# Layer norms whose sums come from the residual copies and whose squares come from ScalarE, with more PSUM banks in the first and last stage and a new instruction order

## The chip, the cores and the metric

The kernel runs on one core of one Trainium2 chip. The metric is the device time of one execution in microseconds (us). The kernel before was timed three times: 4452.18, 4466.68 and 4469.84 us, median 4466.68 us.

## The reference

Sixteen sequences of 512 tokens with 256 features go through six residual sublayers; each one begins with a layer norm of the residual stream `x`. All is float32.

```python
def _layernorm(x, axis=-1, eps=1e-05):
    m = jnp.mean(x, axis=axis, keepdims=True)
    v = jnp.var(x, axis=axis, keepdims=True)
    return (x - m) / jnp.sqrt(v + eps)

# ffn: fp4 quantisation of the rows, gate/up to 704, silu, fp4 again, down to 256
# mamba (L0_attn): in-projection to 2 x 512, conv of 4 taps, dt/B/C, then a scan over time:
h = jnp.exp(dt_t[..., None] * A) * h + (dt_t * x_t)[..., None] * B_t[:, None, :]   # 512 x 16 states
y = jnp.einsum('bds,bs->bd', h, C_t)
# attention (L1_attn): 16 heads of 16, ALiBi, causal softmax;  lora (L1_ffn): dense 256 -> 256 plus 8 gated rank-8 parts

x = x + 0.5 * ffn(_layernorm(x), ...)       # "front"
x = x + mamba(_layernorm(x), ...)           # "head" and "scan"
x = x + 0.5 * ffn(_layernorm(x), ...)       # "back"
x = x + 0.5 * lora(_layernorm(x), ...)      # "lora", first
x = x + attention(_layernorm(x), ...)       # "attention"
x = x + 0.5 * lora(_layernorm(x), ...)      # "lora", second
```

## The kernel before

The residual of a sequence stays in SBUF (`xx`, 128 partitions x 4 tiles of 256 features), with up to five sequences in flight. On each engine the instructions of five threads (feed-forward and head, scan, lora and attention, the norms ahead of them, the lower half of the feed-forward) are woven into one fixed order by the digits of the strings `ORDER`; digit 5 on TensorE is a "keeper", a matmul with zeros that changes nothing. Every dependence between engines is a semaphore wait. A norm is four `bn_stats` and four `bn_aggr` on VectorE (L1580 to L1593), four tiny operations on GpSimd (`rstd`: -mean, variance + eps, power -1/2, bias), and four ScalarE passes that write the normalised `hat`. Each sublayer's result is copied from PSUM to `xx` by ScalarE, in two copies of 512 columns (L1014, L1030, L1094) or four of 256 (L945). The feed-forward takes turns on two PSUM banks (`MB`), the attention scores on two others (`PG`, `PU`), while the scan's operands `u` have two tiles of two banks each.

Of the kernel before, what the change touches and what calls it, by code (L numbers as in the profile page):

```python
# [54 lines left out]
class Steps:  # L55
# [12 lines left out]
    def after(self, run, name):  # L68
# [8 lines left out]
        "00000000000000111000001111000000000000000000111001101111111111111111111111011101100000000000000100000000110000000000010110001111"  # L77
        "11111111111111111111111111111000000000000010101000111000100000000000000011100011221122222222222221212222222222222222111111111222"
        "22121122222222222212211222222222222122112222221110011000000000000100001111100000000000000001001121001101111111112211222222222222"
        "22222222122212222222111222222222222222222221112222222222222211122222211100110000000000010000110111000000001000000001001100112110"  # L80
        "11111112211222222222222222222222222222222112221222112222222222222211222222222222221122222211111011000000000000100000111110000000"
        "00000000000110011211011111112211222222222222222222222222222111222122211122211222222222222221122222222222222112222221110011000000"
        "00000100000111110000000000000000101011020110111111122112222222222222222222222222222112211222111222122222222222222122222222222221"
        "21112222221110011000000000000100010111100000000000000000101110201101111111221111222222222222222222222222222222112221112222222222"
        "22222221122211222222222221122222211100110000000010000011000111000000000000000010011102011011111112211222222222221122222222222222"
        "22211221111222122222222222221222211122222222222222111222112220000000000000010101001110000000010000000000111001121101111122111122"
        "22222222222222222222222222221122211122222222222222222111222222222222221122212221110110000000000000100010111100000000000000000010"
        "01112110111111122112222222222222222222222222222221111222222111222222222222221122222222222222111122222211111000000000000001110000"
        "11110000000020000000000110001111122111112222222222222222112222222222222211112222221112222222222222211112222222222222211222222011"
        "10110000000011111100000000111200000000000000000010011011111112211222211222222222222222222222222221111122211222112222222222222211"  # L90
        "22222222222222111222222110000000000000011010001110000000000000000001111200110111111122112222222222222222222222222222221122211111"
        "22222222222222222112222221212222222112222221110110000000001000000001111100000000000000001101201110011111112211222222222222222221"
        "22222222222221112222222222222122222221122222222222222112221222111111110000200000000010000101111000000000000000010011120201122222"
        "22222222222222222222222221122211222112222222222222211222222222222221122212221111111111121111122222222222222222222222222222222222"
        "222222222222222222222222222222222222222222222222222222222222222222222222222222222222222222222222222222222222222",
    "POOL":
        "33330000333333331111110111011110110111333313333111111111111133331111101101110110113333110333310111101101111122221111333312222111"
        "10111011011102121223313302222101333311010112222122221111111122222222333311111110102221211010111333310313330222212222011101122221"
        "22221111111122223333112212211101101102222101133331133330102222122221011011222222221111111122221122223333111101110122221011101113"
        "33333330221221022221111001112222222211111111222222221333311110110122221101101113333033332222101212221011011222221222111111112222"  # L100
        "22223333111111101022221101011333313333101022221222210111011122222222111111112222222233331111101122220110110111133331010221221122"
        "22013133310112222111222211112222333311222121110101222210101113333110110222222221033131310112222122221111111122223331312222101101"
        "12222011101113333113333022220122221101110112222122221111111122222222333311122212101101110111013332222310102222111303331101122212"
        "22221111111122222222333311111101222201110110111333313333101022221122221101101122221222211111222222223313131111012222101110101133"
        "33102222102221332331101101121222122221111111222222221333131111122221101011010113333222202222110110122220222211111112222111112222"
        "22233323111111122220222211110112222012222111011112222112222111111222211133332222222200222222220022222222222222222222222222222222",
    "ACT":
        "33333000000000440400044040004404444333333003300000000300000000000001001110101110000111100011110001101144400011110411411400011110"
        "44411011441111411333311003303301111000111010011113001001000011111100000000001010111110111330330011113111100004111140400011114400"
        "11114004404111144400110133013300001111034333400411101044400011114031141140441111400001101100001111022220220000000002000210021111"  # L110
        "12001111002222223333202032212211100011110002202222111144004001411140040041111404111144411001100201333311100002424220042202220224"
        "21111324333002242202222022142141132041111444000020111100022222222202222220222211212100000022020211101022000020222222212121011011"
        "11123333222220022111100230021111202111000104411001140044222204202021211122042420411114242242200211011030333000401114333310040041"
        "12411004022222222222222022222422402222111144434110011002001101100222222222220222222221220111020202002001110102200022002122211121"
        "12111001203333021111200302222021102211000111104420401101104242001412110044222204222224242211141002333302111010222233330000440040"
        "01421141220220242222220211122220222422312420224411411400002011110002222222220222222222222111210222111102200000002111001200022222"
        "20020111011102101113332300222221011022103000111124044200011211204400112222412210204222111412202422212211144400003303333331110001"
        "01411142400010224221114222422002222210212221021224324220241111444000010112100002222222222202222222121021210020202020011110220000"
        "22002222122212111111012100333322202211221100320001111000240111241004020414111220422002222041212141220422221144221140000033330001"
        "11104333324001111400444002022111122222222222202242222141021122432444000111021000111102202222222220222222221022110100020022021112"  # L120
        "21000002002022221222111112011110033323222221130021210001112100022111102440041110104222242200421111200442204222442114110020333030"
        "11222311333000044004111100244222112212200224122200224222222242221201113444111140000200011110022222222202222222221121212020002020"
        "02012112100022000022222212111011201111023333022222002231111002011121000240211114004222202240141112400022204111142240222222144111"
        "40000110113333000041114100401111042411110242202220222222202242222224333324201212114441111000020001111022212112202212022222222022"
        "00200200220320200022010022110122221120201111202233332222203220111100211011200021112140400410110142422200422020241041112222444241"
        "00211103303223022111100004400411110204421220204221221201222042242222232323302421212114441111000200011110222202222222022222220112"
        "21120000020200211211002200000220122220322211102101111120033330022202211110002204234111142000204121114004222202202411141222220411"
        "11442222242001111003303333330001014114200411110042224222224200202222111102322422422240222111144400001112100001111022222222222222"
# [122 lines left out]
def build(nc, a, out):  # L251
    with ExitStack() as ctx:
# [72 lines left out]
        class Ffn:  # L325
# [30 lines left out]
            def bank(self, use):  # L356
                return self.banks[self.uses.index(use) % len(self.banks)]
# [374 lines left out]
        def _(eng):  # L732
# [23 lines left out]
            def lead(w, n, norm, q):  # L756
                yield from rstd(norm, q)
# [1104 lines left out]
```

## Time and profile before

| | before |
|---|---|
| median of 3 runs | 4466.68 us |
| profiled execution, its own time | 4467.98 us |
| its span in the trace | 4466.2 us |
| TensorE busy (without weight loads) | 3996.4 us, 89% |
| VectorE busy | 3880.8 us, 87% |
| ScalarE busy | 2371.0 us, 53% |
| GpSimd busy | 1726.5 us, 39% |
| DMA queue q1, share of 16 engines | 71.9% |
| mean granted TensorE clock | 0.962 of full speed |

The span is cut by the profile into 40 equal slices of 111.7 us; the busy shares of VectorE stand at 9 or 8 tenths from slice 3 on and fall to 6, 2 and 2 tenths in the last three slices, where only the last sequence's lora and attention are left. The share of an engine is an average over stages; keepers count as busy TensorE.

### The profile page before, as it was taken

To read this page: it belongs to the slowest core of one execution; us is meant where nothing else is said; L and a number is where in the kernel's file an instruction comes from. 1 tells how busy PE (TensorE), PEld (TensorE's weight loads), DVE (VectorE), ACT (ScalarE), POOL (GpSimd) and SP (SyncE) were. 2 spreads that over 40 slices of the span, in tenths; PEclk is the share of its full clock that TensorE was granted. 3 is DMA by queue.
4 is the path that set the end of the run, shared out by engine and by line. 5 is a ranking of instruction groups with operands and counts; after the bars stand their busy time and mean duration, and the time that the engine had idled before them with its cause. 6 is when DMAs were issued, how large, how long until landed. Compare 5 with 4: busy or idle time off the path is not lost.

```text
span 4466.2 us, 55876 instructions
## 1 busy us (share of the span) xinstructions
PE 3996.4 (89%) x19107; PEld 2067.6 (46%) x19107; DVE 3880.8 (87%) x5708; ACT 2371.0 (53%) x4341; POOL 1726.5 (39%) x1293
## 2 busy tenths in 40 slices
PE   5878889999999999998989999899989999989998
PEld 3333444444545444454544445454544445444453
DVE  7698989898999989999898999899898989988622
ACT  2444455655555565655556565646556555555333
POOL 1154534343434434444343434444443434434200
PEclk9988999998999999999999999999999989999998
DMA  2698788867788877886887787797787678778301
GB/s 62 154 213 199 170 202 171 199 148 182 182 167 200 177 194 164 195 190 158 196 179 187 168 201 171 168 224 159 191 186 183 166 180 192 157 195 177 84 27 29
DMA packets 241440, 753.51 MB, mean 169 GB/s; under 512 B 37650, under 2 KB 132659, under 8 KB 171524
## 3 DMA queue, kind: packets, MB, share of 16 engines
q1 hardware_dynamic: 241156, 749.95, 71.9%
q8 instruction: 151, 2.47, 0.3%
q14 instruction: 133, 1.09, 0.1%
HBM read 647.30 MB, written 101.71 MB: 168 GB/s over the span
## 4 chain that ended last, share of the span: by engine, by line
PE 41%; DVE 33%; DMA 9%; ACT 8%; issue 6%; SPq 2%; POOL 1%; DVEq 0%; ACTq 0%; POOLq 0%
DVE state L1723 9%; PE m L1207 6%; DVE mt L1800 5%; PE m L1234 4%; DVE u L1718 4%; DMA decay<-dt_scratch 3%; PE pd L1433 3%; DMA state<-dtx_scratch 3%; PE y L1296 3%; PE y L1308 2%; DVE front L1657 2%; PE pg L1411 2%; PE pu L1411 1%; ACT decay L1008 1%; PE m L1264 1%
## 5 line engine op out<-in xcount | busy, mean ns | idle before, releaser
L787 POOL TENSOR_TENSOR state<-state,bc 128x1024 f32<-128x1024 f32 x512 | 1266.1, 2473 | 1305.5 <-DVE u L1718 1304.3
L1723 DVE TENSOR_TENSOR_SCAN state<-decay,u 128x1024 f32<-128x1024 f32 x512 | 1166.2, 2278 | 6.2 <-ACT decay L1008 0.9
L1207 PE MATMUL m<-w_gu,hats_m 128*128 128x480 f32 (+1 forms) x1536 | 716.4, 587 | 74.7 <-DVE front L1632 46.7
L1008 ACT ACTIVATE decay<-decay,a_neg 128x511 f32<-128x511 f32 x1024 | 672.7, 713 | 176.1 <-DMA decay<-dt_scratch 175.3
L1718 DVE TENSOR_TENSOR u<-state,bc 128x1024 f32<-128x1024 f32 x512 | 642.5, 1255 | 34.7 <-DMA state<-dtx_scratch 25.9
L1207 PEld LDWEIGHTS m<-w_gu,hats_m 128*128 128x128 f32 x1536 | 270.2, 194 | 356.1 <-issue 161.7
L1154 PE MATMUL y<-minus,zero 128*128 128x512 bf16 x1549 | 414.3, 391 | 2.1 <-ACT vec L862 2.1
L1234 PE MATMUL m<-w_dn,front 128*128 128x256 f32 x1536 | 385.4, 392 | 18.3 <-ACT front L941 17.7
L768 POOL TENSOR_TENSOR front<-front,hsc_m 128x704 f32<-128x704 f32 x128 | 195.9, 1530 | 511.5 <-DVE front L1537 500.5
L1296 PE MATMUL y<-state,sel 128*32 128x512 f32 x2048 | 285.8, 633 | 56.4 <-POOL state L787 56.1
L1234 PEld LDWEIGHTS m<-w_dn,front 128*128 128x128 f32 x1536 | 282.0, 193 | 102.7 <-ACT front L941 51.7
L918 ACT ACTIVATE front<-m 128x240 f32<-128x240 f32 (+1 forms) x384 | 134.1, 360 | 316.1 <-PE m L1207 291.8
L1249 PE MATMUL m<-hats_m,w_in 128*128 128x512 f32 x512 | 251.3, 611 | 25.8 <-DVE front L1657 7.1
L1078 ACT ACTIVATE shared<-pg 128x512 f32<-128x512 f32 (+1 forms) x384 | 215.0, 560 | 101.6 <-PE pg L1414 99.3
L1800 DVE TENSOR_REDUCE mt<-pu 128x1 f32<-128x384 f32 (+3 forms) x368 | 234.3, 637 | 21.2 <-PE pu L1414 16.9
L1154 PEld LDWEIGHTS y<-minus,zero 128*128 128x128 bf16 x1549 | 149.1, 100 | 203.8 <-issue 86.6
L1800 DVE TENSOR_REDUCE mt<-pg 128x1 f32<-128x384 f32 (+3 forms) x336 | 212.2, 632 | 19.7 <-PE pg L1414 18.6
L1078 ACT ACTIVATE shared<-pu 128x512 f32<-128x512 f32 (+1 forms) x320 | 177.1, 554 | 90.7 <-PE pu L1414 86.7
L941 ACT ACTIVATE front<-m 128x512 f32<-128x512 f32 (+1 forms) x256 | 121.8, 489 | 179.3 <-PE m L1227 175.9
L1433 PE MATMUL pd<-shared,va 128*17 128x512 f32 (+3 forms) x2048 | 194.2, 450 | 0.9
L1628 DVE SCALAR_TENSOR_TENSOR front<-front,m 128x240 f32<-128x240 f32 (+1 forms) x384 | 149.3, 389 | 51.2 <-ACT front L918 50.4
L924 ACT ACTIVATE front<-front 128x704 f32<-128x704 f32 x128 | 100.8, 787 | 139.5 <-DVE front L1531 138.7
(266 smaller groups left out, 7115.3 us busy)
## 6 DMA issues: line engine op xcount, KB each, us to landing
decay<-dt_scratch SPq DMA_DIRECT2D x256, 1024.0 KB, 7.4
state<-dtx_scratch SPq DMA_DIRECT2D x256, 1024.0 KB, 11.6
qk_scratch<-shared SPq DMA_DIRECT2D x64, 384.0 KB, 3.7
shared<-qk_scratch SPq DMA_DIRECT2D x384, 64.0 KB
kh<-qk_scratch SPq DMA_DIRECT2D x384, 64.0 KB
xs_scratch<-front SPq DMA_DIRECT2D x16, 1024.0 KB, 9.9
dt_scratch<-front SPq DMA_DIRECT2D x256, 64.0 KB, 2.6
dtx_scratch<-hats_m SPq DMA_DIRECT2D x256, 64.0 KB, 5.9
```

What stands on the lines that cost most here:

```text
L787: eng.tensor_tensor(st, st, bc[:, 1:2, :].to_broadcast([P, WIDE, L]), ALU.mult).then_inc(scan_pool.sem, scan_pool.step(f"c{r}{h}"))
L1008: ins = eng.activation(d, d, ACT.Exp, scale=a_neg[:, g:g + 1])
L1078: eng.activation(pt[:, slot:slot + n, 0:width], heads(f"e{j}{t}{g}", width, n), ACT.Exp).then_inc(att_act.sem, att_act.step(f"e{j}{t}{g}"))
L1154: eng.matmul((Y if mine["y"] else PD)[:, :].rearrange("p (o l) -> p o l", o=L // P), zero16[:, :], minus16[:, :].rearrange("p (o l) -> p o ...
L1207: mm = eng.matmul(f.bank(f"gu{t}{p}")[:, 0:2 * width], norm.hat_t[:, k, t * P:(t + 1) * P], w_gu[:, k, 2 * lo:2 * (lo + width)], start=(k ...
L1234: eng.matmul(down[:, 0:D], f.h_t[:, m, :], w_dn[:, m, :], start=(m == 0), stop=False)
L1249: mm = eng.matmul(bank[:, :], w_in[:, k, m * P:(m + 1) * P], norm.hat_t[:, k, :], start=(k == 0), stop=(k == KD - 1))
L1296: mm = eng.matmul(Y[32 * j:32 * (j + 1), :], sel[:, r % Q, :], state[:, slot, j * L:(j + 1) * L], start=False, stop=(r % Q == Q - 1), skip ...
L1433: eng.matmul(PD[32 * g:32 * g + HD + 1, t * P:L], va[:, t, j * G + g, :], pt[:, (t * G + g) % NPT, 0:L - t * P], start=(t == 0), stop=True ...
L1718: eng.tensor_tensor(u[:, :].rearrange("p (j l) -> p j l", j=WIDE), st.rearrange("p (j l) -> p j l", j=WIDE), bc[:, 0:1, :].to_broadcast([P ...
L1723: eng.tensor_tensor_scan(st, decay[:, n % ND, h * WIDE * L:(h + 1) * WIDE * L], u[:, :], 0.0, ALU.mult, ALU.add).then_inc(scan_dve.sem, sc ...
L1800: eng.tensor_reduce(mt[:, t, g:g + n], heads(f"s{j}{t}{g}", (t + 1) * P, n), AX.X, ALU.max, negate=True).then_inc(att_dve.sem, att_dve.ste ...
```

## The change

Five of the six norms of a sequence (all but "front", whose input comes from memory) no longer use `bn_stats` and `bn_aggr`. The ScalarE copies that write the residual are made per tile of 256 columns with `accum_out`, so that they leave the row sums; ScalarE then makes `less` = -sum/256, and four passes of `Square` with bias `less` and `accum_out` give the sums of squares; GpSimd makes variance, root and bias from them. The `Square` passes write to `hat`, which the normalising pass overwrites. The first feed-forward takes turns on more banks (`MB`, both tiles of `u`, `PG`, `PU`), the last feed-forward and the last attention get the banks that are idle then. All four compute engines and the DMA-issuing engine follow new order strings; the number of operations of the sublayers on TensorE is the same (4993), and the keepers go from 1654 to 1886.

```diff
         norms on VectorE:
-            def lora(i, r, q):
-                x = xx[:, i % NX, :, :]
-                yield
-                if r % 2:
-                    eng.wait_ge(att_act.sem, att_act.after(i, "res1"))
-                else:
-                    eng.wait_ge(f.low_act.sem, f.low_act.after(FFNS.index(("back", i)), f"res{T - 1}"))
-                yield from norm(nr, q, x)
...
             def attention(r, q):
-                yield
-                eng.wait_ge(lora_act.sem, lora_act.after(2 * r, "res1"))
-                yield from norm(nr, q, xx[:, r % NX, :, :])
...
             def lead(w, n, norm_of, q):
+                if w == "front":
...
+                    yield from norm(norm_of, fronts_before(n), xx[:, n % NX, :, :])
         norms on GpSimd:
+            def rstd(n, q, squared):
+                yield
+                eng.wait_ge(n.square, squared)
+                eng.tensor_scalar(n.var[:, :], n.squares[:, :], 1.0 / D, EPS, ALU.mult, ALU.add).then_inc(n.pool.sem, n.pool.step("var"))
+                yield from root(n, q)
         norms on ScalarE:
+            def hats(n, q, x, buffer_free=None, total=None, uses=0):
+                if total is not None:
+                    yield
+                    eng.wait_ge(*total[1])
+                    eng.activation(n.less[:, :], total[0][:, :], ACT.Copy, scale=-1.0 / D).then_inc(n.less_done, 1)
+                    for t in range(T):
+                        yield
...
+                        ins = eng.activation(n.hat[:, t, :], x[:, t, :], ACT.Square, bias=n.less[:, t:t + 1], accum_out=n.squares[:, t:t + 1])
+                        if t == T - 1:
+                            ins.then_inc(n.square, 1)
         the residual copy of the scan (those of lora and attention likewise):
-                for b in range(2):
-                    yield
-                    eng.wait_ge(scan_pe.sem, scan_pe.after(i, f"o{2 * b + 1}"))
-                    eng.activation(xx[:, i % NX, 2 * b:2 * b + 2, :], Y[:, :].rearrange("p (t d) -> p t d", t=2), ACT.Copy
-                                   ).then_inc(scan_act.sem, scan_act.step(f"res{b}"))
+                for t in range(T):
+                    yield
...
+                    eng.wait_ge(scan_pe.sem, scan_pe.after(i, f"o{t // 2 * 2 + 1}"))
+                    eng.activation(xx[:, i % NX, t, :], Y[:, t % 2 * D:(t % 2 + 1) * D], ACT.Copy, accum_out=sums["back"][:, t:t + 1]
+                                   ).then_inc(scan_act.sem, scan_act.step(f"res{t}"))
         banks:
-        f = Ffn("m", front, MB)
+        U = [u[:, 0:L], u[:, L:2 * L]]
+        f = Ffn("m", front, (MB, MB + U + [PG, PU], MB + U))
+            def banks_of(self, r):
+                return self.first if r == 0 else self.last if r == len(FFNS) - 1 else self.banks
-        att_bank = {n: (PG, PU)[k % 2] for k, n in enumerate(att_events)}
+        att_banks = lambda r: [PG, PU] + (MB + [u[:, 0:L], u[:, L:2 * L]] if r == B - 1 else [])
```

The scan's reduction and everything else that is computed stay as they are.

## Rows read from the trace of the kernel before

**Rows 1.** Busy time by stretch, whole core: stretch, engines' busy us (instructions), clock, DMA.

```profile
1000.00:2000.00 1000.00, 923.03 (x4465) 485.54 (x4464) 922.97 (x1364) 574.30 (x1048) 425.39 (x308) 0.97 0.78 183
...
4200.00:4300.00 100.00, 96.14 (x578) 53.06 (x576) 50.83 (x116) 43.59 (x91) 11.87 (x24) 1.00 0.07 19
```

**Rows 2.** Keepers alone (L1154) by stretch: stretch, TensorE busy us (count), weight loads, clock, DMA.

```profile
1000.00:2000.00 1000.00, 67.73 (x240) 22.26 (x240) 0.97 0.78 183
```

**Rows 3.** Groups of instructions by line and form: busy us, mean ns, idle before.

```profile
L1586 DVE BATCH_NORM_STATS2 stats_m<-xx 128x6 f32<-128x256 f32 x192 | 69.6, 410 | 45.4 <-ACT xx L1014 27.1 <-ACT xx L945 13.0 <-ACT vec L862 5.4
L1586 DVE BATCH_NORM_STATS2 stats_r<-xx 128x6 f32<-128x256 f32 x192 | 69.3, 413 | 83.7 <-ACT xx L1094 69.4 <-ACT xx L1030 14.3
...
L1593 DVE BATCH_NORM_AGGREGATE mv_m<-stats_m 128x2 f32<-128x6 f32 x192 | 21.7, 160 | 1.0
L1593 DVE BATCH_NORM_AGGREGATE mv_r<-stats_r 128x2 f32<-128x6 f32 x192 | 20.8, 158 | 1.2
...
L872 ACT ACTIVATE hats_r<-xx,bias_r,rstd_r 128x256 f32<-128x256 f32 x192 | 100.0, 589 | 44.4 <-POOL bias_r L754 44.3
...
L945 ACT ACTIVATE xx<-m 128x256 f32<-128x256 f32 x128 | 48.7, 380 | 170.4 <-PE m L1235 170.1
```

More of the change, by code:

```diff
@@ L305, in __init__ @@
             def __init__(self, tag, memory):
-                self.stats = sb(f"stats_{tag}", [P, T, 6])
-                self.mv = sb(f"mv_{tag}", [P, T, 2])
+                self.squares = sb(f"squares_{tag}", [P, T])
+                if tag != "r":
+                    self.stats = sb(f"stats_{tag}", [P, T, 6])
+                    self.mv = sb(f"mv_{tag}", [P, T, 2])
+                    self.dve = Steps(sem(f"norm_dve_{tag}"), [f"{s}{t}" for s in ("stats", "mv") for t in range(T)])
                 self.var = sb(f"var_{tag}", [P, T])
@@ L313, in __init__ @@
                 self.less, self.bias = sb(f"less_{tag}", [P, T]), sb(f"bias_{tag}", [P, T])
-                self.dve = Steps(sem(f"norm_dve_{tag}"), [f"{s}{t}" for s in ("stats", "mv") for t in range(T)])
-                self.pool = Steps(sem(f"norm_pool_{tag}"), ["less", "var", "rstd", "bias"])
+                self.pool = Steps(sem(f"norm_pool_{tag}"), ["var", "rstd", "bias"])
                 self.act = Steps(sem(f"norm_act_{tag}"), [f"hat{t}" for t in range(T)])
+                self.less_done, self.square = sem(f"norm_less_{tag}"), sem(f"norm_square_{tag}")
         norms = [Norm(f"m{p}", sb(f"hats_m{p}", [P, T * D + KD * L])) for p in range(2)]
         nr = Norm("r", sb("hats_r", [P, T * D + KD * L]))
+        sums = {w: sb(f"sums_{w}", [P, T]) for w in ("back", "head", "lora0", "attention", "lora1")}
         normed = lambda w, n: (norms[WORK.index((w, n)) % 2], WORK.index((w, n)) // 2)
+        fronts_before = lambda n: sum(w == "front" and WORK.index((w, m)) % 2 == WORK.index(("front", n)) % 2 for w, m in WORK[:WORK.index(("front", n))])
+        squared_before = lambda w, n: sum(v != "front" and WORK.index((v, m)) % 2 == WORK.index((w, n)) % 2 for v, m in WORK[:WORK.index((w, n))])
         size_x, small_x = sb("size_x", [P, T * D]), sb("small_x", [P, 3, T * D // QB])
@@ L328, in part @@
                     return memory[:, at:at + n]
-                self.banks = banks
+                self.banks, self.first, self.last = banks
                 self.xn = part(0, I)
@@ L354, in __init__, with bank @@
                 self.uses = ["x0", "x1"] + gu(0) + [n for t in range(T) for n in (gu(t + 1) if t < T - 1 else []) + [f"ht{t}", f"dn{t}"]]
-            def bank(self, use):
-                return self.banks[self.uses.index(use) % len(self.banks)]
+            def banks_of(self, r):
+                return self.first if r == 0 else self.last if r == len(FFNS) - 1 else self.banks
+            def bank(self, r, use):
+                banks = self.banks_of(r)
+                return banks[self.uses.index(use) % len(banks)]
         MB = [pb(f"m{n}") for n in range(2)]
@@ L456, in build @@
         lora_pe = Steps(sem("lora_pe"), ["x0", "x1", "logits", "gm"] + [f"o{t}" for t in range(T)])
-        lora_act = Steps(sem("lora_act"), ["x0", "x1", "exp", "gm", "res0", "res1"])
+        lora_act = Steps(sem("lora_act"), ["x0", "x1", "exp", "gm"] + [f"res{t}" for t in range(T)])
         lora_dve = Steps(sem("lora_dve"), ["logits", "max", "less", "sum", "inverse", "gate", "gm"])
@@ L476, in build @@
         scan_pe = Steps(sem("scan_pe"), [n for r in range(ROUNDS) for n in ([f"skip{r // Q}"] if r % Q == 0 else []) + [f"sum{r}"]] + [f"o{t}" for t in range(T)])
-        scan_act = Steps(sem("scan_act"), [f"decay{r}{h}" for r in range(ROUNDS) for h in range(PARTS)] + ["res0", "res1"])
+        scan_act = Steps(sem("scan_act"), [f"decay{r}{h}" for r in range(ROUNDS) for h in range(PARTS)] + [f"res{t}" for t in range(T)])
         scan_dve = Steps(sem("scan_dve"), [n for r in range(ROUNDS)
@@ L514, in build, with att_bank, heads @@
         att_events = [n for k in range(NG) for n in scores_of(k) + [w for w in after_group(k) if w[0] != "p"]]
-        att_bank = {n: (PG, PU)[k % 2] for k, n in enumerate(att_events)}
-        def heads(event, width, n):
-            return att_bank[event][:, 0:n * width].rearrange("p (g l) -> p g l", g=n)
+        att_banks = lambda r: [PG, PU] + (MB + [u[:, 0:L], u[:, L:2 * L]] if r == B - 1 else [])
+        def att_bank(r, event):
+            banks = att_banks(r)
+            return banks[att_events.index(event) % len(banks)]
+        def heads(r, event, width, n):
+            return att_bank(r, event)[:, 0:n * width].rearrange("p (g l) -> p g l", g=n)
         def run(order, lead, ffn, low, head, scan, lora, attention, *idle):
@@ L756, in lead @@
             def lead(w, n, norm, q):
-                yield from rstd(norm, q)
+                if w == "front":
+                    yield from rstd_of_stats(norm, q, fronts_before(n))
+                else:
+                    yield from rstd(norm, q, squared_before(w, n) + 1)
             def ffn(front, r, n):
@@ L790, in lora @@
             def lora(i, r, q):
-                yield from rstd(nr, q)
+                yield from rstd(nr, q, q + 1)
             def attention(r, q):
-                yield from rstd(nr, q)
+                yield from rstd(nr, q, q + 1)
                 def split_maxima(j):
@@ L868, in hats @@
                     if t == 0:
-                        if buffer_free:
+                        if buffer_free and total is None:
                             buffer_free()
@@ L890, in dtx_stored @@
                         eng.wait_ge(f.pe.sem, f.pe.after(FFNS.index(WORK[p - 2]), "x1"))
-                yield from hats(norm, q, xx[:, n % NX, :, :], dtx_stored)
+                total = {"front": None, "back": (sums["back"], (scan_act.sem, scan_act.after(n, "res3"))),
+                         "head": (sums["head"], (f.low_act.sem, f.low_act.after(FFNS.index(("front", n)), f"res{T - 1}")))}[w]
+                yield from hats(norm, q, xx[:, n % NX, :, :], dtx_stored, total, total and squared_before(w, n))
                 if w != "head":
@@ L901, in ffn @@
                 yield
-                yield from evac_hat(f.act, r, f.pe, normed("front" if front else "back", n)[0].hat_t, (f.bank("x0"), f.bank("x1")))
+                yield from evac_hat(f.act, r, f.pe, normed("front" if front else "back", n)[0].hat_t, (f.bank(r, "x0"), f.bank(r, "x1")))
                 def tanh(t):
@@ L944, in low @@
                     eng.wait_ge(f.low_pe.sem, f.low_pe.after(r, f"dn{t}"))
-                    eng.activation(x[:, t, :], f.bank(f"dn{t}")[:, 0:D], ACT.Copy).then_inc(f.low_act.sem, f.low_act.step(f"res{t}"))
+                    w = "head" if FFNS[r][0] == "front" else "lora0"
+                    if t == 0 and n and w == "head":
+                        eng.wait_ge(normed("head", n - 1)[0].less_done, squared_before("head", n - 1) + 1)
+                    if t == 0 and n and w == "lora0":
+                        eng.wait_ge(nr.less_done, 3 * n - 2)
+                    eng.activation(x[:, t, :], f.bank(r, f"dn{t}")[:, 0:D], ACT.Copy, accum_out=sums[w][:, t:t + 1]
+                                   ).then_inc(f.low_act.sem, f.low_act.step(f"res{t}"))
             def head(i):
@@ L1026, in lora @@
                 eng.activation(gm_t, PU[0:E * R + 1, :], ACT.Copy).then_inc(lora_act.sem, lora_act.step("gm"))
-                for b in range(2):
+                for t in range(T):
                     yield
-                    eng.wait_ge(lora_pe.sem, lora_pe.after(r, f"o{2 * b + 1}"))
-                    eng.activation(xx[:, i % NX, 2 * b:2 * b + 2, :], (PD, PU)[b][:, :].rearrange("p (t d) -> p t d", t=2), ACT.Copy
-                                   ).then_inc(lora_act.sem, lora_act.step(f"res{b}"))
+                    if t == 0:
+                        if i and r % 2 == 0:
+                            eng.wait_ge(nr.less_done, 3 * i - 1)
+                    eng.wait_ge(lora_pe.sem, lora_pe.after(r, f"o{t // 2 * 2 + 1}"))
+                    if r % 2 == 0:
+                        eng.activation(xx[:, i % NX, t, :], (PD, PU)[t // 2][:, t % 2 * D:(t % 2 + 1) * D], ACT.Copy, accum_out=sums["attention"][:, t:t + 1]
+                                       ).then_inc(lora_act.sem, lora_act.step(f"res{t}"))
+                    else:
+                        eng.activation(xx[:, i % NX, t, :], (PD, PU)[t // 2][:, t % 2 * D:(t % 2 + 1) * D], ACT.Copy).then_inc(lora_act.sem, lora_act.step(f"res{t}"))
             def attention(r, q):
-                yield from hats(nr, q, xx[:, r % NX, :, :])
+                yield from hats(nr, q, xx[:, r % NX, :, :], None, (sums["attention"], (lora_act.sem, lora_act.after(2 * r, "res3"))), q)
                 yield
@@ L1090, in attention @@
                     eng.activation(nr.hat_t[:, k, :], (PG, PU)[k][:, :], ACT.Copy).then_inc(att_act.sem, att_act.step(f"a{k}"))
-                for b in range(2):
+                for t in range(T):
                     yield
-                    eng.wait_ge(att_pe.sem, att_pe.after(r, f"o{2 * b + 1}"))
-                    eng.activation(xx[:, r % NX, 2 * b:2 * b + 2, :], (PD, PG)[b][:, :].rearrange("p (t d) -> p t d", t=2), ACT.Copy
-                                   ).then_inc(att_act.sem, att_act.step(f"res{b}"))
+                    if t == 0:
+                        if r:
+                            eng.wait_ge(nr.less_done, 3 * r)
+                    eng.wait_ge(att_pe.sem, att_pe.after(r, f"o{t // 2 * 2 + 1}"))
+                    eng.activation(xx[:, r % NX, t, :], (PD, PG)[t // 2][:, t % 2 * D:(t % 2 + 1) * D], ACT.Copy, accum_out=sums["lora1"][:, t:t + 1]
+                                   ).then_inc(att_act.sem, att_act.step(f"res{t}"))
             run(ORDER["ACT"], lead, ffn, low, head, scan, lora, attention)
@@ L1178, in free @@
             def free(r, use):
-                before = f.uses.index(use) - len(f.banks)
+                before = f.uses.index(use) - len(f.banks_of(r))
                 if before >= 0:
@@ L1195, in ffn @@
                 banks_free("front" if front else "back", n)
-                yield from hat_transposes(norm, f.pe, (f.bank("x0"), f.bank("x1")))
+                yield from hat_transposes(norm, f.pe, (f.bank(r, "x0"), f.bank(r, "x1")))
                 def gate_up(t):
@@ L1215, in low @@
                 for t in range(T):
-                    down = f.bank(f"dn{t}")
+                    down = f.bank(r, f"dn{t}")
                     for part, (lo, hi) in (("a", (0, 4)), ("b", (4, IK))):
@@ L1385, in free @@
                 def free(event):
-                    before = att_events.index(event) - 2
+                    before = att_events.index(event) - len(att_banks(r))
                     if before >= 0:
@@ L1595, in lead @@
             def lead(w, n, norm_of, q):
-                yield
-                if w == "front" and n:
-                    eng.wait_ge(x_loaded, 16 * n)
-                if w == "back":
-                    eng.wait_ge(scan_act.sem, scan_act.after(n, "res1"))
-                if w == "head":
-                    eng.wait_ge(f.low_act.sem, f.low_act.after(FFNS.index(("front", n)), f"res{T - 1}"))
-                yield from norm(norm_of, q, xx[:, n % NX, :, :])
+                if w == "front":
+                    yield
+                    if n:
+                        eng.wait_ge(x_loaded, 16 * n)
+                    yield from norm(norm_of, fronts_before(n), xx[:, n % NX, :, :])
                 if w != "head":
```

373 lines of the change are left out of this document (194 added, 179 removed).

## The prediction, made before the change was timed

> In the steady stretch two engines are near their limit: of 1000 us VectorE is busy 923 and TensorE 923, but 68 us of TensorE are keepers, so its real work is 855 us [rows 1, 2]. VectorE is the tighter one, and every operation taken from it counts, though not fully: the next limit is only some 7% away, and DMA is at 0.78.
>
> The change removes five sixths of the norm statistics from VectorE: 69.6 + 69.3 + 21.7 + 20.8 = 181.4 us, of which five sixths are 151 us [rows 3]. It also takes away the waits of VectorE for a residual copy in front of them, up to 129 us in all, since ScalarE now waits in its place; most of that idle time will only turn up elsewhere, at the consumers of the normalised tiles.
>
> It adds to ScalarE 320 Square passes, at 0.4 to 0.59 us each (the two 256-column forms of the rows) 122 to 189 us, about 16 us for the split copies and a few for the small ones. ScalarE goes from 53% to about 59%, which it can carry, but a norm's latency grows a little (four squares instead of four statistics), and exponentials behind them in ScalarE's queue come later.
>
> The sum: of the 151 us I count 60%, 90 us; the additional banks in the last stage, where VectorE is half idle and the last attention ping-pongs between two banks (100 us at 0.51 [rows 1]), give perhaps 15 us, and the first stage a few. Together 4467 - 107, about 4360 us.
>
> The strongest way to the other side: ScalarE sits between TensorE and VectorE in nearly every chain (scores, tanh, decay), and 200 us of passes in its in-order queue, with sums that chain one norm to the next, delay both engines by more than VectorE is relieved; then the time would be about 4500 us.
>
> I predict 4360 us, with 8 chances in 10 for 4285 to 4440. Chances: faster by over 0.5% 0.84, within 0.5% 0.09, slower by over 0.5% 0.07.

## The result, and the profile after

The changed kernel is faster by about 21 us, a fifth of what was forecast.

| | before | changed |
|---|---|---|
| median of 16 runs | 4459.65 us | 4438.49 us |
| ratio, 95% interval | 1 | 0.9954 (0.9935 to 0.9973) |
| profiled execution, own time | 4467.98 us | 4424.09 us |
| its span | 4466.2 us | 4422.3 us |
| VectorE busy | 3880.8 us | 3757.6 us |
| VectorE idle (span less busy) | 585 us | 665 us |
| ScalarE busy | 2371.0 us | 2574.8 us |
| TensorE busy, keepers among it | 3996.4, 447 us | 3999.6, 492 us |
| mean granted TensorE clock | 0.962 | 0.975 |

The ratio is estimated over all runs, so it is not exactly the quotient of the two medians; gains in us below are taken from it unless two times are subtracted. The two profiled executions lie 44 us apart, twice as far as the medians of many runs, and that of the changed kernel is the fastest of its 16; what follows uses the traces for where time went, and the timed runs for how much.

One difference between the two kernels is easily overlooked. The mean granted TensorE clock over the 16 runs of the changed kernel is 0.971; over the 63 executions of the kernel before that were timed beside the experiments it is 0.965. Among those 63 executions of one and the same kernel the time goes with this mean: some 2.9 us less for each 0.001 more (correlation -0.82), and each experiment with ten runs but the last shows a slope of about the same size. Estimated with that slope, 0.006 more clock is worth some 18 us, nearly the whole measured gain. The two traces fit that: TensorE's own work, busy time less keepers, takes 3549 us before and 3508 us in the changed kernel for the same operations. Whether the clock makes the time, or waits act on both, no run separates; so the mean clock is given with each experiment, and where it differs, the gain in time is not that of the edit alone.

The page of the changed kernel: busy time of each engine, then the shares of the chain that ended last, by engine.

```profile
PE 3999.6 (90%) x19339; PEld 2070.0 (47%) x19339; DVE 3757.6 (85%) x4988; ACT 2574.8 (58%) x5509; POOL 1696.9 (38%) x1213
...
PE 37%; DVE 33%; DMA 9%; ACT 9%; issue 6%; SPq 2%; POOL 2%; DVEq 0%; ACTq 0%; POOLq 0%
```

The same line of the chain for the kernel before:

```profile
PE 41%; DVE 33%; DMA 9%; ACT 8%; issue 6%; SPq 2%; POOL 1%; DVEq 0%; ACTq 0%; POOLq 0%
```

The groups of the norms in the changed kernel, which answer to [rows 3] (columns: busy us, mean ns, idle before):

```profile
L1651 DVE BATCH_NORM_STATS2 stats_m<-xx 128x6 f32<-128x256 f32 x64 | 23.6, 411 | 5.4 <-ACT vec L890 5.4
...
L1658 DVE BATCH_NORM_AGGREGATE mv_m<-stats_m 128x2 f32<-128x6 f32 x64 | 7.1, 158 | 0.2
```

```profile
L904 ACT ACTIVATE hats_r<-xx,less_r 128x256 f32<-128x256 f32 x192 | 95.2, 498 | 1.3
...
L904 ACT ACTIVATE hats_m<-xx,less_m 128x256 f32<-128x256 f32 x128 | 63.6, 502 | 4.2 <-DMA dtx_scratch<-hats_m 2.7
...
L904 ACT ACTIVATION_READ_ACCUMULATOR hats_r<-xx,less_r 128x1 f32 x192 | 36.1, 188 | 0.0
...
L904 ACT ACTIVATION_READ_ACCUMULATOR hats_m<-xx,less_m 128x1 f32 x128 | 24.7, 193 | 0.0
```

The statistics are gone from VectorE as foreseen: 30.7 us are left of 181.4. The engine's busy time fell by 123 us, less than these 151, and the sum of all VectorE groups fell by 157: the records of neighbouring instructions overlap, so what is read off group by group is more than the engine gains. The squares' records add up to 95.2 + 63.6 us, and each is followed by a separate read of the accumulator of 0.19 us, another 61 us of records. These overlap too, as two neighbouring squares show:

```profile
4294.30 0.51 ACT L904 ACTIVATE hats_r<-xx,less_r 128x256 f32<-128x256 f32 x1
4294.71 0.19 ACT L904 ACTIVATION_READ_ACCUMULATOR hats_r<-xx,less_r 128x1 f32 x1
4294.80 0.49 ACT L904 ACTIVATE hats_r<-xx,less_r 128x256 f32<-128x256 f32 x1
```

With its read between, the next square starts 0.50 us after the first, so the read costs the engine far less than its 0.19 us here.

The steady stretch in the changed kernel, whole core and then keepers alone, against [rows 1] and [rows 2]:

```profile
1000.00:2000.00 1000.00, 932.06 (x4519) 489.28 (x4511) 907.71 (x1195) 628.75 (x1344) 412.98 (x289) 0.97 0.78 185
```

```profile
1000.00:2000.00 1000.00, 73.56 (x270) 24.98 (x270) 0.97 0.78 185
```

In a fixed window VectorE was 923 us busy before and is 908 us now. If the engine had set the pace it should still be near 923, with more sequences done. What its idle time was waiting for, the kernel before:

```profile
DVE stats_r L1586 <- ACT xx L1094: 69.4, 11, 12.2
...
DVE lg L1740 <- PE pg L1327: 55.1, 15, 13.3
...
DVE front L1674 <- ACT front L988: 44.5, 16, 16.5
...
DVE stats_m L1586 <- ACT xx L1014: 27.1, 12, 9.8
```

and the changed kernel (us in all, times, longest):

```profile
DVE lg L1795 <- PE pg L1392: 116.5, 17, 21.5
DVE front L1736 <- ACT front L1037: 64.4, 23, 10.0
...
DVE u L1780 <- DMA state<-dtx_scratch: 49.5, 31, 14.5
...
DVE small_x L1583 <- ACT hats_m L913: 44.3, 13, 16.1
```

The waits of the statistics for a residual copy, 124 us, are gone; the first consumers of a norm wait instead. The router's first operation of the lora went from 55 to 117 us of waiting, the quantisation of the normalised rows from 10 to 44 us. The softplus part (L1674, now L1736), which is no consumer of a norm, went from 45 to 64 us.

The span in three parts, by the scan's first and last instruction on VectorE. The middle stage, kernel before and then changed:

```profile
181.00:4158.50 3977.50, 3604.37 (x17222) 1867.43 (x17221) 3661.93 (x5263) 2201.97 (x4014) 1683.35 (x1207) 0.96 0.79 183
```

```profile
169.00:4104.60 3935.60, 3602.97 (x17310) 1854.97 (x17309) 3554.27 (x4597) 2379.16 (x5052) 1655.62 (x1127) 0.97 0.79 185
```

The first scan starts 12 us earlier, the middle stage is 42 us shorter, and the part behind the last scan is 10 us longer (317.7 against 307.7 us), although the last attention within it went from 103.5 to 88.8 us (from the start of its first normalised tile to the start of the copy of its transposed result). VectorE has 108 us less to do in the middle stage and its idle time there grew by 66 us.

### The profile page after: what moved, and what is told of

It is laid out like the page before. It is cut to its first block, busy times and chain, and to the rows that moved or that the text cites. A ratio compares the mean times of both kernels' runs of the same rounds, so it can differ in the third digit from the quotient of the medians.

```text
span 4422.3 us, 56844 instructions
## 1 busy us (share of the span) xinstructions
PE 3999.6 (90%) x19339; PEld 2070.0 (47%) x19339; DVE 3757.6 (85%) x4988; ACT 2574.8 (58%) x5509; POOL 1696.9 (38%) x1213
## 4 chain that ended last, share of the span: by engine, by line
PE 37%; DVE 33%; DMA 9%; ACT 9%; issue 6%; SPq 2%; POOL 2%; DVEq 0%; ACTq 0%; POOLq 0%
DVE state L1785 9%; DVE mt L1854 6%; PE m L1272 5%; DVE u L1780 4%; DMA decay<-dt_scratch 4%; DMA state<-dtx_scratch 3%; PE pd L1498 3%; PE m L1299 3%; PE y L1361 2%; PE y L1373 2%; PE m L1314 2%; ACT decay L1057 2%; PE pg L1476 2%; DVE front L1719 2%; DVE front L1690 1%
## 5 line engine op out<-in xcount | busy, mean ns | idle before, releaser
L1272 PE MATMUL m<-w_gu,hats_m 128*128 128x480 f32 x1472 | 689.6, 588 | 54.4 <-DVE front L1694 29.1
L1219 PE MATMUL y<-minus,zero 128*128 128x512 bf16 x1729 | 446.1, 385 | 2.1 <-ACT vec L890 2.1
L1272 PEld LDWEIGHTS m<-w_gu,hats_m 128*128 128x128 f32 x1472 | 258.7, 194 | 327.5 <-issue 160.9
L1299 PE MATMUL m<-w_dn,front 128*128 128x256 f32 x1476 | 362.0, 388 | 11.0 <-ACT front L984 10.3
L1219 PEld LDWEIGHTS y<-minus,zero 128*128 128x128 bf16 x1729 | 164.7, 99 | 211.3 <-issue 74.5
L961 ACT ACTIVATE front<-m 128x240 f32<-128x240 f32 x368 | 128.4, 359 | 223.5 <-PE m L1272 207.8
L1140 ACT ACTIVATE shared<-pg 128x512 f32<-128x512 f32 x368 | 206.1, 560 | 75.7 <-PE pg L1479 73.3
L1140 ACT ACTIVATE shared<-pu 128x512 f32<-128x512 f32 x306 | 169.4, 554 | 78.5 <-PE pu L1479 75.4
L984 ACT ACTIVATE front<-m 128x256 f32<-128x256 f32 (+1 forms) x248 | 117.4, 489 | 137.7 <-PE m L1292 135.4
L1690 DVE SCALAR_TENSOR_TENSOR front<-front,m 128x240 f32<-128x240 f32 x368 | 142.6, 388 | 37.5 <-ACT front L961 36.6
```

The source lines that it names most:

```text
L1140: eng.activation(pt[:, slot:slot + n, 0:width], heads(r, f"e{j}{t}{g}", width, n), ACT.Exp).then_inc(att_act.sem, att_act.step(f"e{j}{t}{g}"))
L1219: eng.matmul((Y if mine["y"] else PD)[:, :].rearrange("p (o l) -> p o l", o=L // P), zero16[:, :], minus16[:, :].rearrange("p (o l) -> p o ...
L1272: mm = eng.matmul(f.bank(r, f"gu{t}{p}")[:, 0:2 * width], norm.hat_t[:, k, t * P:(t + 1) * P], w_gu[:, k, 2 * lo:2 * (lo + width)], start= ...
L1299: eng.matmul(down[:, 0:D], f.h_t[:, m, :], w_dn[:, m, :], start=(m == 0), stop=False)
```

## The experiments

Three theories were tested. B: VectorE sets the pace, its relief is worth its size, and ScalarE's 204 us of new work gave it back. A: no engine's work sets the pace of the middle stage; in orders fixed on every engine, freed time becomes waiting. D: the DMA loads set it. Besides, where did the measured gain come from: the norms, or the banks at the two ends? The mean clock given with each experiment is that of its timed runs; the kernel before had 0.965 to 0.966 beside them.

### VectorE relieved at the statistics, nothing else changed

```diff
-                    eng.bn_stats(n.stats[:, t, :], x[:, t, :])...
+                    eng.bn_stats(n.stats[:, t, :], x[:, t, 0:cols])...     # cols = 256 for "front", else 8
```

> The kernel before, with the 320 bn_stats of the five norms that the change moves reading 8 columns instead of 256 (their statistics are of 8 columns only): VectorE is relieved of some 80 to 110 us of its 3881 and nothing is added to ScalarE, nothing is reordered. Theory A (VectorE's work is not what sets the pace of the long middle stage; TensorE's queue and the chains between the engines are, so freed time turns into waits): 10 to 35 us faster, ratio 0.992 to 0.998. Theory B (the relief is worth its full size, and the 204 us of new ScalarE work gave it back): 70 us faster or more, ratio under 0.985.

Measured: 4449.11 against 4456.11 us, ratio 0.9982 (0.9962 to 1.0002), mean clock 0.9645 against 0.9651. VectorE's busy time fell from 3880.8 to 3810.5 us.

```profile
PE 3989.6 (90%) x19077; PEld 2068.6 (46%) x19107; DVE 3810.5 (85%) x5708; ACT 2374.9 (53%) x4341; POOL 1728.0 (39%) x1293
```

```profile
L1586 DVE BATCH_NORM_STATS2 stats_r<-xx 128x6 f32<-128x8 f32 x192 | 19.7, 156 | 73.3 <-ACT xx L1094 62.8 <-ACT xx L1030 10.4
...
L1586 DVE BATCH_NORM_STATS2 stats_m<-xx 128x6 f32<-128x8 f32 x128 | 13.0, 155 | 52.5 <-ACT xx L1014 36.7 <-ACT xx L945 15.6
```

So 70 us off VectorE gave about 8 us, with ScalarE untouched; the interval reaches from nothing to 17 us. The idle time in front of the statistics stayed as it was (52.5 + 73.3 us here, 45.4 + 83.7 us in [rows 3]), while VectorE's idle time as a whole grew from 585 to 646 us: the engine waits longer elsewhere. Adding up the pieces of the chain that ended last, statistics and aggregates fill 73 us of it before and 18 us here: 55 us left the chain, and the two traced spans differ by 9 us, so other pieces took most of them. Below A's band of 10 us by a little, and far from B's 70.

### TensorE relieved

```diff
-                        mm = eng.matmul(bank[:, :], w_in[:, k, m * P:(m + 1) * P], norm.hat_t[:, k, :], ...)
+                        mm = eng.matmul(bank[:, 0:L // 2], w_in[:, k, m * P:(m + 1) * P], norm.hat_t[:, k, 0:L // 2], ...)
```

> The kernel before, with the 512 matmuls of the in-projection (L1249) over 256 columns instead of 512, so that half of the projection is not computed: TensorE is relieved of about 110 to 120 us, VectorE and ScalarE of nothing. It is the counterpart of the run with shortened statistics. Theory A with TensorE as the limiting queue: 50 to 110 us faster, ratio 0.975 to 0.989. Theory B (VectorE sets the pace, 0.92 busy in the middle): under 25 us faster, ratio over 0.994.

Measured: 4468.84 against 4456.11 us, ratio 1.0022 (1.0003 to 1.0040), mean clock 0.956; TensorE's busy time fell from 3996.4 to 3905.6 us.

```profile
PE 3905.6 (88%) x19077; PEld 2070.3 (47%) x19107; DVE 3878.3 (87%) x5708; ACT 2369.6 (53%) x4341; POOL 1728.1 (39%) x1293
```

```profile
L1249 PE MATMUL m<-hats_m,w_in 128*128 128x256 f32 x512 | 152.8, 421 | 40.9 <-DVE front L1692 17.4 <-DVE front L1657 11.1 <-DVE front L1677 7.4
```

As timed, the 91 us gave nothing; the kernel was some 10 us slower. But the granted clock was lower in these runs, 0.956 against 0.965, and by the slope above that is worth some 27 us (an estimate). At an equal clock the relief would then be worth some 17 us, a fifth of its size. Either way it stays below the 50 us that A had set for TensorE as the limiting queue, so that part of A falls; that relief of TensorE is worth nothing is not shown.

### ScalarE's squares shortened in the changed kernel

```diff
-  ins = eng.activation(n.hat[:, t, :], x[:, t, :], ACT.Square, bias=..., accum_out=...)
+  ins = eng.activation(n.hat[:, t, 0:8], x[:, t, 0:8], ACT.Square, bias=..., accum_out=...)
```

> The changed kernel, with its 320 Square passes on ScalarE reading 8 columns instead of 256 (the variance is of 8 columns only): ScalarE is relieved of some 90 us of the 204 that the change added. Theory B (ScalarE's new work gave the gain back): 40 us or more faster than the changed kernel, ratio to the kernel before 0.986 or less. Theory A: under 20 us faster than the changed kernel, ratio 0.991 to 0.996.

Measured: 4438.92 us, ratio to the kernel before 0.9951 (0.9922 to 0.9979), mean clock 0.970; the changed kernel has 0.9954 and 0.971. ScalarE's busy time fell from 2574.8 to 2511.5 us.

```profile
L904 ACT ACTIVATE hats_r<-xx,less_r 128x8 f32<-128x8 f32 x192 | 55.3, 290 | 1.3
...
L904 ACT ACTIVATE hats_m<-xx,less_m 128x8 f32<-128x8 f32 x128 | 37.0, 295 | 5.4 <-DMA dtx_scratch<-hats_m 3.9
```

63 us of the 204 us of new ScalarE work taken away gave nothing, so the gain was not given back there. The reads of the accumulator and the split copies stayed in, and their price was not tried. What the traces do show is that a norm did not become slower by them. From the start of the residual copy ahead of it to the start of its first normalised tile, the attention's norm takes 13.8 us before and 10.5 us in the changed kernel (medians of the 16 sequences), that of the second lora 11.3 and 9.9 us.

### VectorE work put back in the changed kernel

```diff
+            def extra():
+                if extras[0]:
+                    eng.wait_ge(spare_done, extras[0])
+                extras[0] += 1
+                eng.tensor_reduce(spare[:, 0:2], w_in[:, :, 0:800], AX.X, ALU.max).then_inc(spare_done, 1)
...
+                    # called ahead of the first VectorE wait of each back, head, lora and attention
```

> The changed kernel, with 80 reductions of a constant tile (1600 elements in a row) on VectorE, one for each of the five norms of a sequence, about where their statistics stood: some 150 us of VectorE work that nothing waits for, put back under the new order; ScalarE keeps its squares. Theory A: 10 to 45 us slower than the changed kernel, ratio to the kernel before 0.998 to 1.006. Theory B (VectorE's work counts in full): 100 us slower or more, ratio 1.018 or more.

Measured: 4542.29 us, in four runs, ratio to the kernel before 1.0196 (1.0157 to 1.0235), mean clock 0.963, 104 us above the changed kernel; VectorE's busy time rose by 139 us.

```profile
L1653 DVE TENSOR_REDUCE spare<-w_in 128x2 f32<-128x1600 f32 x80 | 144.6, 1808 | 0.0
```

Here theory B's number came in and A's did not: work added to VectorE does cost, three quarters of its size as timed. The clock is 0.008 below that of the changed kernel, by the slope above some 24 of the 104 us (an estimate). Added up, 85 of the reductions' 145 us lie on the chain that ended last. Each stands as one block directly ahead of something that waits, so it is not quite the statistics put back. The asymmetry is what the experiment adds. Its likely reason, not tested by itself, is that taking away from one of several chains of nearly equal length uncovers the next, while adding to it lengthens the longest.

### Both engines relieved at once

The edits of the first two experiments together, on the kernel before.

> The kernel before with both reliefs at once: the statistics of five norms over 8 columns (70 us off VectorE, alone worth 8 us) and the in-projection over half of its columns (91 us off TensorE, alone worth nothing: 10 us slower). Theory A1 (VectorE and TensorE are limits side by side, each hides the relief of the other): more than the sum of the two, 30 us faster or more, ratio 0.993 or less. Theory A2 (neither sets the pace; chains of dependent work through all engines, in a fixed order, do, or the DMA loads): about the sum of the two, ratio 0.997 to 1.003.

Measured: 4448.53 against 4457.56 us, ratio 0.9979 (0.9957 to 1.0002), mean clock 0.957. VectorE's busy time fell by 74 us and TensorE's by 85:

```profile
PE 3911.2 (88%) x19077; PEld 2077.9 (47%) x19107; DVE 3806.8 (86%) x5708; ACT 2370.8 (53%) x4341; POOL 1728.8 (39%) x1293
```

About the relief of VectorE alone. Here too the clock is lower, by 0.0085, some 25 us by the slope above, so that at an equal clock the two edits would give some 34 us; the two alone, reckoned in the same way, give about 10 and 17 us. That is about the sum in both reckonings, so there is no sign that the two engines hide much of each other's relief; but 34 us also lies in the band of theory A1, so A1 is not ruled out.

### The scan's decay load halved

```diff
-                    eng.dma_start(decay[:, n % ND, :], replicated(dt_scratch))...
+                    eng.dma_start(decay[:, n % ND, 0:some], replicated(dt_scratch, some))...   # some = 1024 of 2048 from the third round on
```

> The kernel before, with the scan's decay operand loaded over half of its columns (512 KB instead of 1024 KB in each of the 256 rounds, from the third on; the other half is left as it was): a quarter to a fifth less DMA traffic, the same work on the engines. Theory D (the middle stage goes at the pace of the DMA loads, whose share there is 0.79): 40 us faster or more, ratio 0.991 or less. Theory A2 (chains in a fixed order): some of the 154 us that this load has on the chain that ended last is saved, most of it replaced by other waits: 0 to 30 us faster, ratio 0.993 to 1.000.

Measured: 4428.55 against 4457.56 us, ratio 0.9939 (0.9921 to 0.9957), mean clock 0.966, some 27 us faster, within A2's band. The queue's share and the chain by engine:

```profile
q1 hardware_dynamic: 241156, 616.78, 56.5%
...
PE 43%; DVE 38%; issue 8%; ACT 7%; POOL 2%; DMA 1%; SPq 1%; DVEq 0%; ACTq 0%; POOLq 0%
```

The DMA's 9% of the chain, about 390 us, shrank to 1%, and the time fell by 27 us: for the rest a parallel chain through TensorE and VectorE of nearly the same length took over. The DMA loads are not the pace either, though they weigh more than the statistics.

### The banks alone, in the kernel before and its own order

```diff
+        f = Ffn("m", front, (MB, MB + U + [PG, PU], MB + U))
...
+        att_banks = lambda r: [PG, PU] + (MB + [u[:, 0:L], u[:, L:2 * L]] if r == B - 1 else [])
```

Besides, every use of a bank looks up its set, and VectorE's reciprocal in the attention gets one wait more.

> The kernel before, with its own norms and its own order, and the additional PSUM banks of the first and last feed-forward and of the last attention: one part of the change alone. Theory P (what was gained comes from the two ends: the scan starts 12 us earlier and the last attention takes 15 us less, and the norms gave nothing net): 8 to 27 us faster, ratio 0.994 to 0.998. Theory N (the ends gave nothing in themselves, the gain is that of the norms): within 4 us, ratio 0.999 to 1.001.

Measured: 4449.12 against 4457.56 us, ratio 0.9976 (0.9955 to 0.9996), mean clock 0.966, about 11 us faster by the ratio. The scan still starts at 181.1 us, so under the old order the banks of the first stage gave nothing. The last attention took 93.2 us instead of 103.5, but the clock differs there as well. Its stretch in the kernel before, with the banks alone, and in the changed kernel:

```profile
4328.00:4431.80 103.80, 88.06 (x488) 33.19 (x486) 30.69 (x56) 38.61 (x71) 3.34 (x16) 0.88 0.16 49
```

```profile
4321.70:4415.50 93.80, 75.81 (x488) 35.16 (x487) 29.28 (x56) 37.03 (x72) 3.38 (x17) 0.95 0.18 54
```

```profile
4298.10:4387.00 88.90, 78.73 (x522) 36.47 (x520) 29.14 (x56) 36.41 (x71) 3.36 (x16) 1.00 0.19 57
```

Less its keepers (15, 17 and 22 us), TensorE needs 73 us for this attention before, 59 us with the banks alone and 57 us in the changed kernel. These are 14 and 16 us less for the same work at a higher clock, and the stretch is shorter by 10 and 15 us, so what the banks gave there cannot be told from what the clock gave. The reverse, the changed kernel with the old banks, and the new norms under the old order were not timed.

### VectorE relieved in the scan's own chain

```diff
-                        eng.tensor_tensor(u[:, :]..., st..., bc[:, 0:1, :].to_broadcast([P, WIDE, L]), ALU.mult)
+                        eng.tensor_tensor(u[:, :]...[:, :, 0:some], st...[:, :, 0:some], bc[:, 0:1, 0:some]..., ALU.mult)   # some = 452 of 512
```

> The kernel before, with the scan's multiply on VectorE (L1718, 512 instructions of 1255 ns) over 904 instead of 1024 columns (the last 60 time steps of each half keep old values): about 70 us less for VectorE, as much as with the shortened statistics, but in the scan's own chain. Theory S (where VectorE is relieved decides: the statistics stand in places where the fixed order of the other engines leaves room, the scan's instructions do not): 35 us faster or more, ratio 0.992 or less. Theory A2 (relief of one engine is worth little wherever it is): 0 to 20 us faster, ratio 0.9955 or more.

Measured: 4435.92 against 4458.14 us, ratio 0.9944 (0.9925 to 0.9963), mean clock 0.966, some 25 us faster; VectorE's busy time fell by 62 us.

```profile
L1719 DVE TENSOR_TENSOR u<-state,bc 128x904 f32<-128x904 f32 x511 | 574.4, 1124 | 40.4 <-DMA state<-dtx_scratch 36.6 <-issue 0.2
```

Between the two bands: 0.4 us per us freed, against 0.1 at the statistics. The intervals of the two runs just overlap, so that the place matters is likely, and not settled.

## Why the prediction was wrong

The forecast was 4360 us, 107 us or 2.4% faster than the 4467 us it started from, by taking five of six norms' statistics off VectorE; measured were 4438.49 against 4459.65 us, ratio 0.9954 (0.9935 to 0.9973). The direction was right, the size was not. The measured time does lie just inside the stated range of 4285 to 4440 us, but only because that range reached up to a gain of a quarter of the forecast one; a change within 0.5% had been given a chance of 0.09.

**The main cause: work taken off VectorE at the statistics is worth about a tenth of its size, not the 60% that was counted.** With the statistics shortened in place, and nothing added or moved, 70 us less VectorE work made the kernel 8 us faster (0.9982, interval 0.9962 to 1.0002, so 17 us at most; 60% would have been 42 us), at nearly the same mean granted TensorE clock (0.9645 against 0.9651). VectorE's load does not set the pace of the middle stage. What does was found by elimination only. Relief of one engine or of the loads gave little: 8 us for 70 at VectorE's statistics, nothing as timed for 91 us at TensorE and for 63 us at ScalarE's squares, 27 us for half of a large DMA load. What is left is a web of dependent steps across the engines, in orders that are fixed on each; no run changed an order alone, so this is argued, not shown.

Step by step:

- *VectorE, at 923 of 1000 us, is the tighter of two engines near their limit, so 60% of its relief counts.* This step failed. It counted 0.11 (0 to 0.24 by the interval), not 0.60. TensorE is not the one limit that hid the rest. 91 us off TensorE alone gave nothing as timed (1.0022), though at a mean clock of 0.956 against 0.965; corrected for that, by an estimate from the timed runs, it would be some 17 us. Both reliefs together, 74 and 85 us, gave 0.9979, no more than VectorE alone, or some 34 us with the same correction. A high busy share was read as the limit; here it showed only that the waits are short. In the Trainium skill, Perfetto Trace Analysis (Identifying the Most-Contended Engine) says to take the engine with the highest occupancy and to optimise it first, and that occupancy is a fair measure of how close VectorE is to its roofline. By that rule the relief should have paid, and here the measurement decides against it.
- *151 us of statistics leave VectorE.* Right as a sum of groups; the engine's busy time fell by 123 us, since neighbouring records overlap.
- *The waits of VectorE for the residual copy, up to 129 us, mostly turn up elsewhere.* Right, and this was a large part of the story rather than a side remark: 124 us of these waits went, VectorE's idle time rose from 585 to 665 us all the same, and the waits now stand at the first consumers of a norm (the router's logits 55 to 117 us, the quantisation of the rows 10 to 44 us).
- *ScalarE can carry 140 to 205 us more, but a norm's latency grows a little.* The first half was right: its busy time rose by 204 us, and 63 us less of it, by squares over 8 columns in the changed kernel, changed nothing (0.9951 against 0.9954). The second half was not: from the residual copy to the first normalised tile the attention's norm went from 13.8 to 10.5 us. The rival that ScalarE's queue would cost more than VectorE gains, about 4500 us, did not come about.
- *The banks give 15 us in the last stage, where the last attention stands at a VectorE share of 0.51, and a few in the first.* The last attention is 14.7 us shorter in the trace, but part of that is luck. The row with 0.51, 4200 to 4300 us, is not this attention: it holds the last feed-forward and the end of the sequence before. The last attention runs from 4328 to 4432 us, with VectorE busy for 0.30 of it and a granted clock of 0.88, against 1.00 in the changed kernel, so the banks and the clock share the 14.7 us. With the banks alone in the kernel before, the kernel took 4449.12 against 4457.56 us (0.9976, interval 0.9955 to 0.9996), about 11 us by the ratio. The rest of the part behind the last scan grew by 25 us in the changed kernel, nearly all of it between the last feed-forward's result and the last attention: the attention of the sequence before writes its result 32 us after that feed-forward instead of 8.5 us.

The sum left the clock out. The changed kernel runs at a mean granted clock of 0.971 against 0.965, and by the slope among the runs of the kernel before, 2.9 us for 0.001, that alone goes with some 18 us. The change has 232 keepers more and a new order; which of them raised the clock was not tried. So the 21 us are not one gain. The banks (11 us), the relief at the statistics (8 us) and the clock (18 us, an estimate, 4 of them already in the run with the banks) add up to more than 21, and no run tells them apart. The ratio 0.9954 over 0.9976 leaves about 10 us for the norms and the new order together, with an uncertainty of about 13 us.

The chain of waits of the kernel before could have warned. Statistics and aggregates fill 73 of its 4466 us, and in the changed kernel what is left of them is 9 us, while squares and the small pass ahead of them fill 38 us: a net of 25 us. Even such a net was far above what came out in time elsewhere: in the run with shortened statistics 55 us left the chain for 8 us of time, and with half of the scan's decay load about 345 us of DMA left it for 27 us.

Two results do not fit a simple "VectorE does not matter". 80 reductions put back on VectorE in the changed kernel, 139 us of busy time, cost 104 us (some 24 of them may be the clock, 0.963 against 0.971). And 62 us less in the scan's multiply gave 25 us. The likely reading is that load counts where it stands as a block directly ahead of a wait, or in the scan, while the statistics stood where others were late anyway. How much of the 0.1 against 0.4 is the place, and how much the scatter of the runs, stays open.

## What to carry to other kernels

Before work is moved off the busiest engine of an interleaved kernel with a fixed order, shorten it in place (fewer columns) and time that: here one such run would have shown 8 us where 151 were on offer. What the moved work fills on the chain that ended last is no estimate of its worth: 55 us left it for 8 us of time. Work that is added need not be the mirror image of work that is taken away: 139 us added cost 104, 70 us removed gave 8. And compare the mean granted clock of the runs before a gain of half a per cent is put down to an edit: here executions of one kernel differ by 2.9 us for 0.001 of it.

## What the runs showed of the hardware

Accumulating on ScalarE is two records: the pass and a read of the accumulator of 188 to 199 ns. The Square pass over 256 columns took 498 ns; over 8 columns it still took 290 ns. Consecutive squares with their reads start 0.49 to 0.50 us apart, so the read's record lies over the passes around it and costs the engine much less than its length.

The same VectorE operation with two SBUF inputs varies with what GpSimd does. The subtraction in the softplus part (L1674, now L1736, 64 times) has a median of 691 ns before and 692 ns after, but its mean went from 740 to 829 ns, and its longest is 2883 ns. Two of the 64 took over 2 us before and five in the changed kernel. All seven started while a GpSimd operation on the scan's state was running, and ended 0.55 us after the end of one. One of them in the changed kernel, with the GpSimd operation beside it:

```profile
1596.47 5.14 POOL L815 TENSOR_TENSOR state<-state,bc 128x1024 f32<-128x1024 f32 x2 [2.28 <-DVE u L1780]
...
1599.76 2.39 DVE L1736 TENSOR_TENSOR front<-front 128x512 f32<-128x512 f32 x1 [0.58 <-ACT front L1037]
```

GpSimd's pair ends at 1601.61 and the VectorE operation at 1602.15 us, 0.54 us later, a little less than it takes alone. Three times in the kernel before the VectorE operation started first, by 0.17 us, and kept its 0.68 to 0.69 us, while the GpSimd operation took 2.72 to 2.73 us instead of 2.35. The Trainium skill, SBUF — State Buffer (SBUF: two separate sides), describes a port pair shared by the two engines that whoever starts first holds for the whole instruction, and names a VectorE operation with two SBUF inputs against a GpSimd operation that reads SBUF; this trace agrees, with 2.39 us instead of 0.69.

The granted TensorE clock behind the last scan was 0.94 before and 1.00 in the changed kernel, which is the 2.4 GHz level throughout; there keepers take 64 instead of 46 us. In the kernel before it fell at 4312 us:

```profile
4305.00:4312.00 7.00, 4.57 (x31) 3.21 (x31) 1.40 (x7) 2.57 (x6) 0.00 (x0) 0.98 0.21 75
4312.00:4319.00 7.00, 6.54 (x18) 4.91 (x19) 0.15 (x1) 0.59 (x1) 0.00 (x0) 0.53 0.00 0
```

TensorE had been busy for 4.57 of the 7 us ahead of that. The four matmuls of L1341 at 4314.00 us took 2.08 us, at the 1.2 GHz level; four of the same line at 4296.48 us, at the upper level, took 1.13 us. Over the whole profiled execution TensorE's own work, busy time less keepers, went from 3549 to 3508 us with the mean clock from 0.962 to 0.975. What such a difference buys in time was not tried by itself; among the timed runs of the kernel before, 0.001 of clock goes with 2.9 us.
